# Three attention layers and a gated MLP on one core: a second tile for the third layer's input, its norm in earlier slots, scale and shift on ScalarE, coherence in two parts, the post norm a slot later

### What is the reference?

```python
# layer 1: attention, with the softmax scaled by a gate
coh = sigmoid(tanh([x, state] @ Wc1.T + bc1) @ Wc2.T + bc2)
mod = attn * coh; mod = mod / (mod.sum(-1) + 1e-8); mod = 0.79 * mod + 0.21 * field
x = x + (mod @ v) @ Wout.T + bout
# layer 2: masked attention, the norm BEHIND it ("post")
o = softmax(mask(q @ k.T * scale)) @ v @ Wo.T
x = x + o / sqrt(mean(o*o) + 1e-6) * rms_scale * (1 + sc) + shift
# layer 3: the norm AHEAD of the attention ("pre"), then a gated MLP with a norm of its own
h = g * x * rsqrt(mean(x*x) + 1e-6) + b
x = x + softmax(q(h) @ k(h).T * scale) @ v(h) @ Wo.T
x = x + (silu(n(x) @ gate.T) * (n(x) @ hid.T)) @ out.T
# layer 4: a quaternion rotation of the features, folded into the MLP's store
```

### What was edited?

The third layer's x lands in a new tile `xin` (the first two layers use it for everything; group 2G alone lands in `xf`). The scaling reads `xin` and writes `xf`; the load of a group is issued one body earlier, behind the eighth unit of body i for group i + 3, and waits for the scaling of the group before it. Squares move from slot 7 to 2, adding them from 8 to 3, `norm_sum` from 9 to 5, the root from 9 to 5, the reciprocal from 10 to 6, the scaling from 11 to 7. Scale and shift go from VectorE (slots 0 and 1 of the next body) to ScalarE (slots 9 and 10). The post norm of the second layer goes one slot later, with both halves of `norm_add` in slot 11. The coherence product of the first layer is issued in two parts, in slots 3 and 4, and what reads it one slot later.

```diff
-        xf = sb("xf", [P, CH, T])
+        xin, xf = sb("xin", [P, CH, T]), sb("xf", [P, CH, T])
...
+        def landing(n):
+            return xf[:] if isinstance(n, int) and n == 2 * G else xin[:]
+        def operand(n):
+            return xf[:] if lay(n) == 2 else xin[:]
...
# iterate: one more body of each layer stands outside the loop
-                with eng.Fori(lo + 1, lo + G - 2) as i:
+                with eng.Fori(lo + 1, lo + G - 3) as i:
                     body(i)
+                body(lo + G - 3)
...
# sync
             def load(n):
-                if positive(n):
+                if isinstance(n, int) and n == 2 * G + 1:
+                    sp.wait_ge(x_split, 2 * G)
+                elif lay(n) == 2 and not (isinstance(n, int) and n == 2 * G):
+                    sp.wait_ge(norm_step[1], 2 * local(n))
+                    sp.sem_inc(load_begun, 1)
+                elif positive(n) and not (isinstance(n, int) and n == 2 * G):
                     sp.wait_ge(x_split, n)
-                move(x_in[lay(n)], n, xf[:], False, x_loaded)
+                move(x_in[lay(n)], n, landing(n), False, x_loaded)
...
-                    if u == 5 and has(i, 2):
+                    if u == 5 and has(i, 2) and lay(i + 2) < 2:
                         load(i + 2)
+                    if u == 7 and has(i, 3) and lay(i + 3) == 2:
+                        load(i + 3)
...
# tensor
-                    if s == 3 and lay(i) == 0:
-                        coherence(i)
+                    if s in (3, 4) and lay(i) == 0:
+                        coherence(i, s - 3)
-                    if s == 7 and post(i):
+                    if s == 5 and pre(i):
+                        norm_sum(i, 1, i + 2)
+                    if s == 8 and post(i):
                         norm_sum(i, 0, i - 1)
-                    if s == 9 and pre(i):
-                        norm_sum(i, 1, i + 2)
...
# scalar
+            def norm_end(n, m):
+                if m == 0:
+                    act.wait_ge(norm_step[1], 2 * local(n) + 2)
+                for c in (2 * m, 2 * m + 1):
+                    for b in range(NB):
+                        part = xf[:, c, b * P:(b + 1) * P]
+                        last = nc.scalar.activation(part, part, ACT.Identity, bias=bt[1][:, c, b:b + 1], scale=gt[1][:, c, b:b + 1])
+                if m == 1:
+                    last.then_inc(x_normed, 1)
...
-                    if s == 7 and post(i):
+                    if s == 2 and pre(i):
+                        act.wait_ge(x_loaded, 16 * (i + 3))
+                        squares(norm_turn(1, i + 2), landing(i + 2))
+                    if s == 5 and pre(i):
+                        deviation(i, 1, i + 2)
+                    if s == 8 and post(i):
                         deviation(i, 0, i - 1)
-                    if s == 7 and pre(i):
-                        act.wait_ge(x_loaded, 16 * (i + 3))
-                        squares(norm_turn(1, i + 2), xf[:])
-                    if s == 9 and pre(i):
-                        deviation(i, 1, i + 2)
+                    if s in (9, 10) and pre(i):
+                        norm_end(i + 2, s - 9)
...
# vector (the coherence steps move from slots 3 and 4 to 4 and 5)
-                    if s < 2 and positive(i) and has(i, 1) and pre(i - 1):
-                        norm_end(i + 1, s)
-                    if s == 9 and post(i):
+                    if s == 10 and post(i):
                         norm_scale(0, i - 1)
-                    if s == 6 and post(i):
+                    if s == 3 and pre(i):
+                        norm_gains(1, i + 2)
+                        add_squares(norm_turn(1, i + 2))
+                    if s == 6 and pre(i):
+                        norm_start(i, 1, i + 2)
+                    if s == 7 and pre(i):
+                        norm_scale(1, i + 2)
+                    if s == 7 and post(i):
                         norm_gains(0, i - 1)
                         add_squares(norm_turn(0, i - 1))
-                    if s == 8 and post(i):
+                    if s == 9 and post(i):
                         norm_start(i, 0, i - 1)
-                    if s == 8 and pre(i):
-                        norm_gains(1, i + 2)
-                        add_squares(norm_turn(1, i + 2))
-                    if s == 10 and pre(i):
-                        norm_start(i, 1, i + 2)
-                    if s >= 10 and post(i):
-                        norm_add(i - 1, s - 10)
-                    if s == 11 and pre(i):
-                        norm_scale(1, i + 2)
+                    if s == 11 and post(i):
+                        for m in range(2):
+                            norm_add(i - 1, m)
```

More of the change, by code:

```diff
@@ L434, in attention @@
         turned, turn_begun = [sem(f"turned{n}") for n in range(TURNED)], sem("turn_begun")
+        load_begun = sem("load_begun")
         v_first, v_rest, v_second, v_split = sem("v_first"), sem("v_rest"), sem("v_second"), sem("v_split")
@@ L532, in b_order @@
                 return before + ["coh", "vsum0", "ot0", "vsum1"]
-            return before + (["post"] if post(i) else []) + (["pre"] if pre(i) else []) + ["ot0"]
+            return before + (["pre"] if pre(i) else []) + (["post"] if post(i) else []) + ["ot0"]
         def b_turn(i, name):
@@ L548, in norm_turn @@
                 return n - 17 + 1 if kind == 0 else n - 16
-            turns = [(m, i) for i in range(ALL) for m, yes in ((0, post(i)), (1, pre(i))) if yes]
+            turns = [(m, i) for i in range(ALL) for m, yes in ((1, pre(i)), (0, post(i))) if yes]
             return turns.index((0, n + 1) if kind == 0 else (1, n - 2))
+        def landing(n):
+            return xf[:] if isinstance(n, int) and n == 2 * G else xin[:]
+        def operand(n):
+            return xf[:] if lay(n) == 2 else xin[:]
         def residual(n):
@@ L720, in weigh_values, with coherence @@
                 mm.then_inc(pv_done, 1)
[L722 to L732, removed]
+            def coherence(i, b):
+                if b == 0:
+                    if positive(b_turn(i, "coh")):
+                        pe.wait_ge(b_free, b_turn(i, "coh"))
+                    pe.wait_ge(t_split, 2 * (i + 1))
+                both = bank_b[:, 2 * b * H:2 * (b + 1) * H]
+                for c in range(CH):
+                    nc.tensor.matmul(both, th[:, c, b * P:(b + 1) * P], k["wc2"][:, c, :], start=(c == 0), stop=(c == CH - 1), skip_group_check=True)
+                for c in range(CH):
+                    mm = nc.tensor.matmul(both[:, 0:H], tl[:, c, b * P:(b + 1) * P], k["wc2"][:, c, 0:H], start=False, stop=(c == CH - 1), skip_group_check=True)
+                if b == NB - 1:
+                    mm.then_inc(b_full, 1)
             def sum_values(i, m):
@@ L907, in high_x @@
                     act.wait_ge(a_full[1], a_done(n - 1, ("q", 1)))
-                nc.scalar.activation(xh[:], xf[:], ACT.Copy).then_inc(x_high, 1)
+                nc.scalar.activation(xh[:], operand(n), ACT.Copy).then_inc(x_high, 1)
             def new_weights(i, s):
@@ L1078, in norm_scale @@
             def norm_scale(kind, n):
-                tile = (af, xf[:])[kind]
+                tile, src = ((af, af), (xf[:], landing(n)))[kind]
+                if kind == 1 and positive(local(n)):
+                    dve.wait_ge(x_split, n)
                 dve.wait_ge(norm_step[kind], 2 * local(n) + 1)
[L1082 to L1093, removed]
+                nc.vector.tensor_tensor(tile, src, bcast_mid(rs[kind], CH), ALU.mult).then_inc(norm_step[kind], 1)
             def norm_add(n, m):
@@ L1109, in low_x @@
                 dve.wait_ge(x_high, n + 1)
-                nc.vector.tensor_tensor(xl[:], xf[:], f32(xh[:]), ALU.subtract).then_inc(x_split, 1)
+                nc.vector.tensor_tensor(xl[:], operand(n), f32(xh[:]), ALU.subtract).then_inc(x_split, 1)
             nc.vector.memset(eps[:], 1e-6).then_inc(eps_set, 1)
@@ L1135, in body @@
                         low_output(i, 0)
+                    if s == 5 and lay(i) == 0:
+                        dve.wait_ge(coh_e, i + 1)
+                        nc.vector.tensor_scalar_add(ce[:], ce[:], 1.0).then_inc(coh_step, 1)
+                        dve.wait_ge(coh_step, 5 * i + 1)
+                        nc.vector.reciprocal(cc[:], ce[:]).then_inc(coh_step, 1)
+                        dve.wait_ge(coh_step, 5 * i + 2)
+                        nc.vector.tensor_scalar_add(c8[:], cc[:], 1e-8).then_inc(coh_step, 1)
+                        dve.wait_ge(coh_step, 5 * i + 3)
+                        nc.vector.reciprocal(c8[:], c8[:]).then_inc(coh_step, 1)
+                        dve.wait_ge(coh_step, 5 * i + 4)
+                        nc.vector.scalar_tensor_tensor(out=cf[:], in0=cc[:], scalar=1.0 - FIELD, in1=c8[:], op0=ALU.mult, op1=ALU.mult).then_inc(coh_step, 1)
                     if s in (5, 7, 9, 11):
@@ L1146, in body @@
                         low_x(i + 1)
-                    if s == 3 and lay(i) == 0:
```

(3 more changed lines are left out.)

### What does the profiler show before the change?

One profiled execution on the slowest core, in us unless ns is written; L12 is line 12 of the kernel. 1 busy time (PEld: TensorE's weight loads), 2 busy tenths in 40 slices (PEclk: granted clock), 3 DMA queues, 4 the chain that ended last, 5 costly groups with the idle time before them and its releaser, 6 DMA issues. The chain is left out here.

```text
span 3312.2 us, 69898 instructions
## 1 busy us (share of the span) xinstructions
PE 3003.0 (91%) x27253; PEld 2586.4 (78%) x27253; DVE 2113.3 (64%) x3768; ACT 1382.6 (42%) x2219; POOL 629.4 (19%) x434
## 2 busy tenths in 40 slices
PE   6999999998999999877877887859999999999998
PEld 5899999987888888766766776748888888888886
DVE  5777777767777777776655666655443445456644
ACT  3444555444555555544444444433222223222221
POOL 1122222222111111321111111112222122111111
PEclk7999999999999999988988988969999999999999
DMA  3333333344433333433223322342111222111111
GB/s 134 79 86 89 82 86 81 80 114 100 101 89 93 97 92 92 110 89 90 63 73 86 81 65 76 83 130 94 51 52 63 89 91 75 51 51 38 51 39 38
DMA packets 493835, 266.67 MB, mean 81 GB/s; under 512 B 410753, under 2 KB 468225, under 8 KB 493217
## 3 DMA queue, kind: packets, MB, share of 16 engines
q1 hardware_dynamic: 493728, 265.21, 29.9%
HBM read 122.53 MB, written 41.94 MB: 50 GB/s over the span
## 5 line engine op out<-in xcount | busy, mean ns | idle before, releaser
L868 ACT ACTIVATE att_shifted<-att_shifted,keep_lift 128x512 f32<-128x512 f32 x384 | 276.7, 721 | 397.3 <-DVE att_shifted L1017 395.5
L1013 DVE TENSOR_REDUCE att_top<-att_bank_s 128x4 f32<-128x512 f32 x384 | 264.1, 688 | 206.1 <-PE att_bank_s L704 201.6
L1604 DVE TENSOR_TENSOR mlp_act_t<-mlp_bank_u,mlp_sg 128x512 f32<-128x512 f32 x128 | 88.5, 691 | 453.9 <-ACT mlp_sg L1506 450.3
L1506 ACT ACTIVATE mlp_sg<-mlp_bank_g 128x512 f32<-128x512 f32 x128 | 76.6, 598 | 630.0 <-PE mlp_bank_u L1419 629.9
L1646 POOL TENSOR_TENSOR mlp_al<-mlp_act_t,mlp_ah 128x512 fp32r<-128x512 f32 x128 | 175.0, 1367 | 856.6 <-ACT mlp_ah L1512 856.6
L1021 DVE TENSOR_TENSOR att_pq<-att_shifted,att_pq 128x512 f16<-128x512 f32 x384 | 323.9, 843 | 7.1 <-ACT att_pq L863 7.1
L863 ACT ACTIVATE att_pq<-att_shifted 128x512 f16<-128x512 f32 x384 | 241.4, 629 | 116.3 <-DMA att_pt<-att_pq 107.9
L719 PEld LDWEIGHTS att_bank_o<-keep_v,att_pt 128*128 128x128 f16 x7680 | 225.7, 97 | 79.4 <-issue 27.9
L719 PE MATMUL att_bank_o<-keep_v,att_pt 128*128 128x34 bf16 x7680 | 259.9, 179 | 29.8 <-DVE att_of L1043 18.6
L1209 POOL TENSOR_TENSOR att_vr<-att_vf,keep_v 128x512 f32<-128x512 f32 x96 | 108.3, 1150 | 925.9 <-ACT keep_v L895 925.9
L1017 DVE TENSOR_TENSOR att_shifted<-att_bank_s,att_top 128x512 f32<-128x512 f32 x384 | 265.6, 692 | 16.6
(11 more groups left out here) (253 smaller groups left out, 8222.1 us busy)
## 6 DMA issues: line engine op xcount, KB each, us to landing
resid<-att_xres SPq DMA_DIRECT2D x47, 512.0 KB, 2.9
att_xf<-resid SPq DMA_DIRECT2D x32, 512.0 KB, 4.0
mlp_xf<-resid SPq DMA_DIRECT2D x32, 512.0 KB, 4.8
mlp_res<-resid SPq DMA_DIRECT2D x32, 512.0 KB, 4.7
att_xres<-resid SPq DMA_DIRECT2D x31, 512.0 KB, 3.8
att_xf<-in_x SPq DMA_DIRECT2D x16, 512.0 KB, 4.0
att_xres<-in_x SPq DMA_DIRECT2D x16, 512.0 KB, 3.8
mlp_yt<-resid SPq DMA_DIRECT2D x16, 512.0 KB, 6.7
```

Of the source, the lines that this page charges most:

```text
L868: nc.scalar.activation(shifted[:, u % 2], shifted[:, u % 2], ACT.Exp, bias=k["lift"][:, 0:1], scale=SCALE).then_inc(exp_done, 1)
L1013: nc.vector.reduce_max(top[:, u % 2, :], bank_s, AX_X).then_inc(top_ready, 1)
```

### How fast was the old version?

| what | before |
|---|---|
| median of 3 runs (lowest to highest) | 3312.38 us (3309.78 to 3313.76) |
| the profiled execution: its own time, span | 3314.0 us, 3312.2 us |
| TensorE matmul busy, share of the span | 3003.0 us, 91% |
| VectorE busy | 2113.3 us, 64% |
| ScalarE busy | 1382.6 us, 42% |
| GpSimd busy | 629.4 us, 19% |
| mean granted TensorE clock | 0.951 |

### Faster or slower?

Change in run time: -3.6%.

The changed kernel takes 3193.89 us (median of 4 runs, 3191.07 to 3196.67) against 3311.5 us (median of 4 runs of before on the same chip). The ratio is 0.9644, with a 95% interval of 0.9628 to 0.9661: 118 us less. The prediction was 3182 us, in a range of 3145 to 3225 us. The profiled execution has a span of 3193.4 us and a mean granted clock of 0.966 (before: 0.951).

The account below looks back on a forecast made before the run. The prediction took TensorE in the third layer to be bound by a chain of other engines, not its own work. From 3312 us it took 136 (waits) and 22 (clock) and added 28 (VectorE): 3182 us, range 3145 to 3225.

Parts of the forecast that it names:

- The waits: Third layer, TensorE: waits for squares' sum (6.1 us) and root (2.4 us) both go, 136 us less over 16 norms.
- the late load of x: Third layer: the 6.1 us wait comes from x loading late, because the previous group must first read out xf.
- The clock in the third layer: Third layer, TensorE: fewer holes raise the clock, 45 us in 14 bodies, of which half, 22 us, is counted.
- The price on VectorE: Third layer, slots 6 and 7: scores wait behind reciprocal and scaling; 2 us a body charged, 28 us more.
- The two loads of ScalarE's tables between exponentials: Third layer, ScalarE: Sqrt and Exp table loads between exponentials, named beside the charge of 2 us a body, 28 us.
- The coherence: First layer: splitting the coherence product changes nothing, since TensorE is full there; no gain or loss counted.
- The later post norm: Second layer: its short wait goes, but additions pile up at the body's end; counted as zero.

### Why was the prediction right in sum, and which of its steps missed?

The main cause of the 118 us: in every body of the third layer TensorE used to stand still 6.1 us for the sum of squares of the next x and 2.4 us for the root behind it, and behind each wait it worked some microseconds at a lowered clock; the new order takes these two waits away, and a body went from 47.85 to 38.88 us. Thirteen bodies of that layer account for 116.6 of the 118.8 us by which the profiled spans differ: in them 112 us of the two waits went, 45 us came back through the clock, and 41 us of new short waits came in.

**The waits.** The prediction said that both go entirely, 8.5 us a body for 16 norms, 136 us. Both left the list of waits. The size of a wait was right, the count too large: 13 bodies had them in full, 112 us. The norms that run during the second layer's last bodies and around the change of layer kept their waits: between 1300 and 1500 us TensorE still waits 22.4 us for sums of squares, about what it did before (22.3 us), and this stretch gained 7.5 us.

**Why the waits were there.** The prediction laid the first wait on the late load of x, since its tile had to be read out first. That was only part: in the kernel before ScalarE waits for that load 1.7 us a body (22.3 us over 13). With the landing tile and the early load alone, and every step of the norm in its old slot, the kernel took 3270.3 us, 44 us less than before, a body 44.6 us, and TensorE still waited 4.2 us for the sum and 2.5 us for the root. The squares stood behind the last unit's softmax on ScalarE, and the adding of them behind it on VectorE, as the timeline shows, though x had long landed. The early slots took the rest, 5.6 us a body: with tile and early slots, but scale and shift on VectorE as before, a body took 39.0 us. The third part of the change, scale and shift on ScalarE, is worth 0.1 us a body by this; without it the kernel took 3200.9 us, which can't be told from the whole change.

**The clock in the third layer.** I counted 22 us for it, half of an estimate of 45 us from granted clocks. Over 13 whole bodies the clock rose from 0.89 to 0.98 and TensorE's busy time fell from 38.3 to 34.8 us a body, 45 us in all: the estimate was close as it stood, and halving it had no reason in the rows.

**The price on VectorE.** I charged 2 us a body for the reciprocal and the scaling in slots 6 and 7, where scores wait for VectorE, 28 us. The waits that are new in the changed kernel come to 41 us over 13 bodies, 3.1 us a body. The cause was right in part, the place and the size were not: the largest new wait, 1.9 us a body, is that of the weighted values in slot 8, behind the reciprocal; the scores wait about 0.3 us in slot 7, and 0.6 us in slot 5, where the prediction had nothing. Ahead of that, in slot 3, VectorE's copy of the gains takes 2355 ns instead of 164 ns, as it stands still until GpSimd's split of x ends. Whether this stall costs time is not shown: with the copy moved to slot 5 the kernel took 3195.9 us, no less, since the next operation stood still in its place. Moving the reciprocal two slots later did not bring more than its uncertainty (3190.8 us) either: the waits fell by 0.8 us a body, but TensorE's busy time rose by 0.5 us at a lower clock. The two loads of ScalarE's tables between exponentials (1283 ns each), also part of this charge, don't show: TensorE waits for probabilities once in 540 us, for 0.6 us.

**The coherence, which "changes nothing, since TensorE is full in the first layer".** This step failed. The split is worth 10 us: put back in one part, the kernel took 3204.3 us instead of 3193.9 us. TensorE was full in its records, 536.6 of 540 us, but not at full clock. In 7 of the layer's 14 bodies, sixteen products of 32 and 16 columns in one stretch were followed by about 4 us at a granted clock of 0.57. In two parts they were in none, and the layer's clock is 1.00 instead of 0.98.

**The later post norm, counted as zero.** This step failed too, the other way. It costs 19 us: with the post norm in its old slots the kernel took 3174.6 us. The prediction expected its short wait to go and the additions at the body's end to cost about as much. Instead the wait for the sum grew from 1.2 to 2.65 us a body, in slot 8, where TensorE has no scores left to issue, and the later waits for weighted values all but went. The total of the two hardly changed (30.7 us in 540 us before, 33.6 us in the changed kernel), but in 12 of 14 bodies the one long hole is followed by about 4 us at a clock of 0.58, and the second layer's clock fell from 0.99 to 0.96. That the hole, and not the later additions, is the cause is read from the trace; no run moved one without the other.

So the mechanism in the third layer was foreseen in the main, the two waits and the clock behind them, though not what held the sum up. Its terms were off by 24 us (waits, too large), 23 us (clock, too small) and 13 us (price, too small), and the two side changes that were called free weighed -10 and +19 us. That the sum came within 12 us is in part luck. The Trainium skill says in "TensorE: Matmul & The Clock Gate", section "HAM oscillation — how this bites in real kernels", that a wait which recurs in every step of a loop can put the engine back to its lower clock every time. The trace agrees in the second layer of the changed kernel: the clock falls behind the hole in 12 of 14 bodies, in one of them with 1.35 us busy in 4 us and then a clock of 0.58. The example there waits longer in each step than the 2.65 us here. In the first layer of the kernel before, the clock fell with no idle gap recorded.

### What carries over to other kernels?

Where a small side chain (a norm of the next tile) runs among a pipelined main loop, first ask which other work of the same engine it stands behind, not only when its data arrive: the early load alone shortened a body by 3.3 us, the early slots with it by 8.9 us. Never call a slot change free because the engine is full or because the sum of waits stays the same; look at the granted clock in windows of a few microseconds, since one hole of 2.65 us a body cost more than two or three that came to about the same. And when a stalled operation is moved, look at what takes its place.

### What did the runs show of the hardware?

VectorE stood still for GpSimd. In the changed kernel a 128x8 copy between tiles in SBUF started at 1694.28 us and ended when GpSimd's split of x did. VectorE's and GpSimd's rows of the timeline (start, duration):

```profile
1694.28 2.35 DVE L1100 COPY att_gt<-keep_g 128x8 f32 x1
```

```profile
1694.07 2.54 POOL L1222 TENSOR_TENSOR att_xl<-att_xf,att_xh 128x1024 fp32r<-128x1024 f32 x1 [3.62 <-ACT att_xh L936]
```

The ends are 1696.63 and 1696.61 us. The Trainium skill's "SBUF — State Buffer", section "Who interferes with whom", says that a VectorE instruction with two SBUF inputs contends with a GpSimd instruction that reads SBUF, that one in a two-port mode, which a copy can enter, contends with GpSimd too, and that whoever issues first then holds the shared ports for its whole instruction while the other blocks. The traces agree: GpSimd's split started first and the copy took 2355 ns instead of 164 ns, and with the copy moved away the addition of two halves of the squares took 2879 ns instead of 678 ns. That the copy ran in a two-port mode is not recorded.

The granted clock fell to 0.57 for about 4 us, most of them at the lower level of 1.2 GHz, behind 1.9 us of 16 narrow products, although TensorE's records show no gap there. It did so in 7 of 14 bodies of the first layer before the change; what sets these apart from the other 7 is open.

ScalarE loads a table three times in most third-layer bodies of the changed kernel, where it did so twice before: the third load (1283 ns, 11 of them in 540 us) stands ahead of the copy that writes the values v in bf16. It stayed when scale and shift were put back on VectorE, so it doesn't come from them. With the landing tile and the early load alone it is not there, so it came with the earlier slots; which of them brings it, no run shows.
